# Loads in order of use, early weight splits, late maxima and a ring of two in a perceiver block

## What was changed

wk moves from the second load queue (ScalarE's) to the first (SyncE's), between the first context block and wq; x and the small part of the table stay on the second. The list ORDER is changed: each maximum group of keys comes sooner, the groups ("M", 1, 2) and ("M", 1, 3) become four halves ("MH", ...) behind the first four steps, and ("MB", 1) comes behind the fifth. The score ring goes from three to two. ScalarE splits the value weights right behind the first block's keys, context blocks 2 and 3 together, and sums the rows of wo while the values are projected. There are 13 warming products instead of 11.

```diff
--- before.py
+++ after.py
@@ -107,15 +107,20 @@
     K = lambda n: [("K", c, n) for c in range(DC)]
     V = lambda *ts: [("V", t) for t in ts]
     M = lambda c, n: [("M", c, n)]
-    order = [("X",), ("K", 0, 0), ("QP",), ("K", 1, 0)] + K(1) + V(0, 1) + M(0, 0) + V(2, 3) + M(1, 0) + V(4)
-    order += M(0, 1) + K(2) + M(1, 1) + V(5, 6, 7) + M(0, 2) + K(3) + M(1, 2) + V(8, 9, 10) + M(0, 3)
-    order += V(11, 12) + M(1, 3) + [("UP",), ("MB", 0), ("MB", 1)]
-    return order + [("S", s) for s in range(len(STEPS))]
+    order = [("X",), ("K", 0, 0), ("QP",), ("K", 1, 0)] + K(1) + M(0, 0) + V(0, 1) + M(1, 0) + V(2)
+    order += M(0, 1) + V(3, 4) + K(2) + M(1, 1) + V(5, 6, 7, 8) + M(0, 2) + K(3) + V(9, 10) + M(0, 3)
+    order += V(11, 12) + [("UP",), ("MB", 0)]
+
+    late = [[("MH", n, f)] for n in (2, 3) for f in range(2)] + [[("MB", 1)]]
+    for s in range(len(STEPS)):
+        order += [("S", s)] + (late[s] if s < len(late) else [])
+    return order
 
 
 ORDER = project_order()
 M_GROUPS = [i for i in ORDER if i[0] == "M"]
-SC = 3
+M_HALVES = [(c, n, f) for _, c, n in M_GROUPS for f in range(2)] + [(1,) + i[1:] for i in ORDER if i[0] == "MH"]
+SC = 2
 PR = 3
 HALF = HC // 2
 
@@ -254,6 +259,11 @@
         att_ps, ot_ps, kt_ps = bank[1], bank[2][:, P:2 * P], bank[2][:, 2 * P:4 * P]
         logits_ps, experts_ps, wgt_ps, fold_ps = bank[2], bank[4:8], bank[3], bank[1]
 
+        def max_banks(c, n, f):
+
+            at = 4 + 2 * (f if ("M", c, n) in M_GROUPS else 1)
+            return banks[:, at:at + 2]
+
         block = ctx.enter_context(nc.Block())
 
 
@@ -266,6 +276,7 @@
                 sp.dma_start(raw[:, :, c], io["ctx_t"][:, c].rearrange("(c p) t -> p c t", p=P)).then_inc(ctx_loaded[n], 16)
 
             load_context(0)
+            sp.dma_start(wkv[:, :, 0:D], io["wk"].rearrange(by_rows, p=P)).then_inc(wk_loaded, 16)
             sp.dma_start(wq[:], io["wq"].rearrange(by_rows, p=P)).then_inc(wq_loaded, 16)
             load_context(1)
             sp.dma_start(wkv[:, :, D:2 * D], io["wv"].rearrange(by_rows, p=P)).then_inc(wv_loaded, 16)
@@ -395,7 +406,7 @@
 
 
             pe.wait_ge(warm_ready, 1)
-            keep_clock(11, what=warm)
+            keep_clock(13, what=warm)
 
             def turn_x():
                 pe.wait_ge(first_loaded, 16)
@@ -448,24 +459,19 @@
                 if t % 2 or t == NT - 1:
                     ins.then_inc(v_full, 1)
 
-            def m_free(i, half):
-
-                if i:
-                    pe.wait_ge(m_taken, 2 * (i - 1) + half + 1)
-
-            def max_scores(c, n):
+            def max_scores(c, n, f, before):
 
                 pe.wait_ge(qbd_ready, c + 1)
                 pe.wait_ge(khi_ready, DC * n + c + 1)
-                for g in range(PAIRS):
-                    if g % 2 == 0:
-                        m_free(M_GROUPS.index(("M", c, n)), g // 2)
+                i = M_HALVES.index((c, n, f))
+                if i >= before:
+                    pe.wait_ge(m_taken, i - before + 1)
+                for g in (2 * f, 2 * f + 1):
                     at = slice(g * PAIR, (g + 1) * PAIR)
-                    ins = pe.matmul(m_bank[g][:, 0:width(n)],
+                    ins = pe.matmul(max_banks(c, n, f)[:, g % 2, 0:width(n)],
                                     qbd_hi[at, c, 2 * g:2 * g + 2, :].rearrange("p h q -> p (h q)"),
                                     k_hi[at, c, cols(n)], start=True, stop=True)
-                    if g % 2:
-                        ins.then_inc(m_full, 1)
+                ins.then_inc(m_full, 1)
 
             def spread_max(c):
 
@@ -487,8 +493,6 @@
                     pe.wait_ge(v_ready, NP)
                 elif s == 1:
                     pe.wait_ge(m_taken, 2 * len(M_GROUPS) - 1)
-                elif s == 2:
-                    pe.wait_ge(m_taken, 2 * len(M_GROUPS))
                 if s >= SC:
                     pe.wait_ge(p_ready, s - SC + 1)
 
@@ -533,6 +537,7 @@
             def project_bias():
 
                 pe.wait_ge(bias_ready, 1)
+                pe.wait_ge(m_taken, len(M_HALVES))
                 for i, part in enumerate((bv_wo_hi, bv_wo_lo)):
                     pe.matmul(out_ps[:, 0:DM + 1], ones[:], part[:], start=(i == 0), stop=True, skip_group_check=True)
 
@@ -564,7 +569,10 @@
                 elif item[0] == "V":
                     project_v(item[1])
                 elif item[0] == "M":
-                    max_scores(*item[1:])
+                    for f in range(2):
+                        max_scores(*item[1:], f, 2)
+                elif item[0] == "MH":
+                    max_scores(1, *item[1:], 1)
                 elif item[0] == "MB":
                     spread_max(item[1])
                     if item[1] == 0:
@@ -578,7 +586,6 @@
                     if s + SC < len(STEPS):
                         score(s + SC)
                     if s == len(STEPS) - 3:
-                        pe.wait_ge(p_ready, len(STEPS) - 2)
                         project_bias()
                         project_out(0)
             halves = [slice(f * NQ, (f + 1) * NQ) for f in range(2)]
@@ -691,7 +698,6 @@
         def _(act):
             act.dma_start(x_in[0:NQ, :], io["x"]).then_inc(x_loaded, 16)
             act.dma_start(const[:, 0:C_FIRST], io["table"][:, 0:C_FIRST]).then_inc(first_loaded, 16)
-            act.dma_start(wkv[:, :, 0:D], io["wk"].rearrange("(c p) n -> p c n", p=P)).then_inc(wk_loaded, 16)
             act.preload_act_table_set("natural_log_exp_and_others")
 
             turns = [0]
@@ -745,17 +751,24 @@
                     keep_k_hi(*item[1:])
                     if item == ("K", 1, 0):
                         split_hi(1)
-                    elif item == ("K", 0, 1):
                         act.wait_ge(wv_loaded, 16)
                         act.activation(w_hi[:, :, D:2 * D], wkv[:, :, D:2 * D], ACT.Copy).then_inc(vhi_ready, 1)
-                    elif item[1] == 1 and item[2] + 1 < NCH:
-                        split_hi(item[2] + 1)
+                    elif item == ("K", 1, 1):
+                        split_hi(2)
+                        split_hi(3)
                 elif item[0] == "QP":
                     keep_q()
                 elif item[0] == "V" and (item[1] % 2 or item[1] == NT - 1):
                     keep_v(item[1] // 2)
-                elif item[0] == "MB":
-                    keep_max(item[1])
+                    j = item[1] // 2 - 3
+                    if j >= 0:
+                        if j == 0:
+                            act.wait_ge(wo_loaded, 16)
+                        else:
+                            act.wait_ge(wo_summed, j)
+                        sum_rows(wo_pad, j, wo_mean[:, j:j + 1], wo_summed)
+                elif item == ("MB", 0):
+                    keep_max(0)
                 elif item[0] == "S":
                     s = item[1]
                     p = STEPS[s][1]
@@ -765,20 +778,15 @@
                         act.wait_ge(pv_done, s - PR + 1)
                     act.activation(probs[s % PR][0:r, :, 0:n].rearrange("p h t i q -> p h t (i q)"),
                                    s_bank[0:r, s % SC * 2:s % SC * 2 + 2, 0:n * HALF * NQ].rearrange("p h (t i) -> p h t i", t=n), ACT.Exp, scale=DH ** -0.5).then_inc(p_ready, 1)
-                    if 2 <= s < 6:
-                        if s == 2:
-                            act.wait_ge(wo_loaded, 16)
-                        else:
-                            act.wait_ge(wo_summed, s - 2)
-                        sum_rows(wo_pad, s - 2, wo_mean[:, s - 2:s - 1], wo_summed)
-                    elif 7 <= s < 11:
-                        if s == 7:
+                    if s < 4:
+                        if s == 0:
                             act.wait_ge(wol_loaded, 16 * 2)
                             act.wait_ge(wo_summed, 4)
                         else:
-                            act.wait_ge(wol_summed, s - 7)
-                        i = s - 7
-                        sum_rows(wo_lat[i // 2], i % 2, wo_mean[:, 4 + i:5 + i], wol_summed)
+                            act.wait_ge(wol_summed, s)
+                        sum_rows(wo_lat[s // 2], s % 2, wo_mean[:, 4 + s:5 + s], wol_summed)
+                    elif s == 5:
+                        keep_max(1)
 
             def token_scale(L, src, factor, eps):
 
@@ -884,14 +892,13 @@
                 dve.wait_ge(q_split, 1)
                 dve.tensor_tensor(q_lo[:], q_f[:], q_hi[:].bitcast(F32), ALU.subtract).then_inc(q_split, 1)
 
-            def keep_max(c, n):
-                i = M_GROUPS.index(("M", c, n))
-                for f in range(2):
-                    dve.wait_ge(m_full, 2 * i + f + 1)
-                    dve.tensor_reduce(maxima[:, c, 2 * f:2 * f + 2, n], banks[:, 4 + 2 * f:6 + 2 * f, 0:width(n, real=True)],
-                                      AX.X, ALU.max).then_inc(m_taken, 1)
-                if n == NCH - 1:
-                    dve.wait_ge(m_taken, 2 * i + 2)
+            def keep_max(c, n, f):
```

(24 more changed lines are left out.)

## What the kernel has to compute

```python
def _L0_xattn_ref(q, k, v, Wq, bq, Wk, bk, Wv, bv, Wo, bo):
    qh = _split_heads(q @ Wq + bq)
    kh = _split_heads(k @ Wk + bk)
    vh = _split_heads(v @ Wv + bv)
    scores = jnp.einsum('bhsd,bhtd->bhst', qh, kh) / np.sqrt(D_K)
    attn = jax.nn.softmax(scores, axis=-1)
    out = jnp.einsum('bhst,bhtd->bhsd', attn, vh)
    out = out.transpose(0, 2, 1, 3).reshape(B, S, D_MODEL)
    return out @ Wo + bo

x = x + _L0_xattn_ref(_layernorm(x), ctx_1024, ctx_1024, Wq, bq, Wk, bk, Wv, bv, Wo, bo)
x = x + _L0_attn_ref(_layernorm(x), ...)   # two latent / local attention layers
x = x + _L0_ffn_ref(_layernorm(x), ...)    # top-1 of 8 experts
```

## Baseline

| | |
|---|---|
| time, median of 3 runs | 110.9 us (110.51 to 111.1) |
| profiled execution | 110.78 us |
| span of the slowest core (core 6) | 109.0 us |
| spans of the eight cores | 106.7 to 109.0 us |
| mean granted clock of the cores | 0.905 to 0.979 |
| PE busy | 92.2 us (85%) |
| DVE, ACT, POOL busy | 41.5, 41.6, 36.8 us |

### Its profile

One profiled execution on the slowest core, in us unless ns is written; L12 is line 12 of the kernel. 1 busy time (PEld: TensorE's weight loads), 2 busy tenths in 40 slices (PEclk: granted clock), 3 DMA queues, 4 the chain that ended last, 5 costly groups with the idle time before them and its releaser, 6 DMA issues.

```text
span 109.0 us, 2474 instructions; the slowest of 8 cores (106.7 to 109.0 us)
## 1 busy us (share of the span) xinstructions
PE 92.2 (85%) x1049; PEld 64.0 (59%) x1049; DVE 41.5 (38%) x100; ACT 41.6 (38%) x93; POOL 36.8 (34%) x56
## 2 busy tenths in 40 slices
PE   6920985929999989899759999997998999899990
PEld 2300874809868867689658888884453536354530
DVE  0211434240468795988040006000637124313831
ACT  1330123450222724232199859761065217313120
POOL 3002005716000399000000099989997006003000
PEclk9997555555599999999999999999999999999999
DMA  2999977999200000000000000000000000000001
GB/s 20 216 229 297 276 118 233 342 341 318 102 3 6 0 0 0 0 0 6 3 0 6 0 6 3 6 6 0 0 6 0 0 0 3 0 6 0 0 0 24
DMA packets 4651, 7.02 MB, mean 64 GB/s; under 512 B 344, under 2 KB 4384, under 8 KB 4384
## 3 DMA queue, kind: packets, MB, share of 16 engines
q1 hardware_dynamic: 4144, 6.46, 20.8%
q10 hardware_dynamic: 496, 0.40, 1.5%
HBM read 6.80 MB, written 0.07 MB: 63 GB/s over the span
## 4 chain that ended last, share of the span: by engine, by line
PE 57%; DVE 11%; POOL 10%; DMA 8%; ACT 7%; issue 3%; ACTq 1%; DVEq 0%; POOLq 0%
PE banks L432 13%; DMA wkv<-wk_dram 8%; PE banks L446 7%; PE banks L394 5%; PE banks L503 5%; DVE maxima L891 4%; PE banks L674 3%; POOL wo_pad L352 3%; PE banks L464 3%; POOL bv_part L360 3%; PE banks L528 2%; ACT k_hi L726 2%; PE banks L543 2%; POOL bv_wo L361 2%; PE banks L657 2%
## 5 line engine op out<-in xcount | busy, mean ns | idle before, releaser
L891 DVE TENSOR_REDUCE maxima<-banks 128x2 f32<-128x896 f32 (+2 forms) x16 | 14.9, 986 | 5.7 <-PE banks L464 5.6
L301 POOL TENSOR_TENSOR ctx_lo<-raw,ctx_hi 128x448 fp32r<-128x448 f32 (+2 forms) x6 | 6.7, 1133 | 29.1 <-ACT ctx_hi L711 29.1
L766 ACT ACTIVATE probs<-banks 128x1024 f32<-128x1024 f32 (+1 forms) x14 | 13.3, 966 | 3.2 <-PE banks L513 3.0
L394 PE MATMUL banks<-ident_b 128*128 128x512 bf16 x43 | 12.2, 381 | 0.0
L726 ACT ACTIVATE k_hi<-banks,const 128x448 fp32r<-128x448 f32 (+2 forms) x8 | 4.8, 596 | 16.1 <-PE banks L432 16.1
L446 PE MATMUL banks<-w_hi,ctx_hi 128*128 128x256 f32 (+1 forms) x26 | 9.0, 348 | 2.1 <-DVE w_lo L913 2.1
L528 PE MATMUL banks<-probs,v 128*17 128x64 f32 (+1 forms) x416 | 8.3, 220 | 1.7 <-ACT probs L766 1.7
L432 PE MATMUL banks<-ctx_hi,w_hi 128*128 128x448 f32 (+2 forms) x16 | 6.1, 473 | 4.2 <-DVE w_hi L859 2.8
L877 DVE SCALAR_TENSOR_TENSOR k_lo<-banks,const,k_hi 128x448 fp32r<-128x448 f32 (+2 forms) x8 | 5.1, 635 | 9.0 <-ACT k_hi L726 9.0
L528 PEld LDWEIGHTS banks<-probs,v 128*17 128x17 f32 (+1 forms) x416 | 6.1, 97 | 3.8 <-DVE banks L923 1.9
L446 PE MATMUL banks<-w_lo,ctx_hi 128*128 128x256 f32 (+1 forms) x26 | 8.3, 319 | 0.0
(11 more groups left out here) (173 smaller groups left out, 179.0 us busy)
## 6 DMA issues: line engine op xcount, KB each, us to landing
ew<-expert_w_dram SPq DMA_DIRECT2D x1, 2048.0 KB, 14.5
raw<-ctx_t_dram SPq DMA_DIRECT2D x2, 448.0 KB, 9.6
wo_pad<-wo_dram SPq DMA_DIRECT2D x1, 512.0 KB, 12.4
raw<-ctx_t_dram SPq DMA_DIRECT2D x1, 449.0 KB, 11.6
lqkv<-l_wqkv_dram SPq DMA_DIRECT2D x1, 384.0 KB, 13.5
raw<-ctx_t_dram SPq DMA_DIRECT2D x1, 256.0 KB, 3.8
wq<-wq_dram SPq DMA_DIRECT2D x1, 256.0 KB, 5.5
wkv<-wk_dram ACTq DMA_DIRECT2D x1, 256.0 KB, 8.6
```

Source lines behind the costliest of these rows:

```text
L301: pool.tensor_tensor(ctx_lo[:, e, c], raw[:, e, c], ctx_hi[:, e, c].bitcast(F32), ALU.subtract).then_inc((lo0_ready, lo1_ready)[e], 1)
L394: pe.matmul(idle, what[:], what[:].unsqueeze(1).to_broadcast([P, 4, P]), start=True, stop=True)
L766: act.activation(probs[s % PR][0:r, :, 0:n].rearrange("p h t i q -> p h t (i q)"), s_bank[0:r, s % SC * 2:s % SC * 2 + 2, 0:n * HALF * NQ] ...
L891: dve.tensor_reduce(maxima[:, c, 2 * f:2 * f + 2, n], banks[:, 4 + 2 * f:6 + 2 * f, 0:width(n, real=True)], AX.X, ALU.max).then_inc(m_take ...
```

## Measured

Faster: a run takes 8.1% less time than it did.

The kernel takes 101.67 us (101.07 to 102.34) against 111.0 us (110.51 to 111.62) before: ratio 0.919, 95% interval 0.910 to 0.928. The range was 97.0 to 104.8 us around 101.3. The profiled execution took 102.34 us, with spans of 95.9 to 100.5 us; the slowest core is core 5.

The account below looks back on a forecast made before the run. Until the first attention step, a chain through an often idle TensorE bounds the kernel, then TensorE itself. Waits of 2.7 + 2.13 + 1.69 + 0.58 = 7.1 us and 2.5 us of clock, off 110.9, give 101.3 us, range 97.0 to 104.8.

Parts of the forecast that it names:

- The start: First key projection: wk as second transfer of the first queue lets it start near 8.4 instead of 11.1, 2.7 us.
- The value weights: Value projection: splitting the value weights before the second block of keys removes TensorE's wait of 2.13 us.
- The clock: Early half-clock period: closed gaps and 13 warming products give back 0 to 6.3 us; 2.5 us taken.
- The attention steps: First weighted sum: a ring of two and the second maxima spread after the fifth step remove 1.69 us of waiting.
- the moved products come back between the steps: Attention steps: maxima products moved from ahead of the first weighted sum run between steps instead; no size given.
- The bias: Bias after the steps: wo's row sums about 15 us earlier keep GpSimd's chain from holding it, 0.58 us.
- The way to the other side: Attention steps: two score buffers make TensorE wait out every exponential, 13.5 us in all, ending at 114.8 us; given little.

## Looking back

### Why the prediction was right, and where it was not

**The main cause.** The kernel went from 111.0 to 101.67 us chiefly because TensorE no longer waits for the key weights wk and no longer for the low part of the value weights, and because its clock comes back sooner without these waits. With these two put back and all else as changed, the kernel took 108.93 us, so they are 7.3 of the 9.3 us. The rest of the change brought about 2 us: with the late maxima and the ring of two put back the kernel took 103.20 us, 1.5 more, and the wait of 0.58 us before the bias is gone. The new order of the early maxima groups was not put back alone, so what it brings by itself is not shown.

**The start: right.** The forecast was that wk, as second transfer of the first queue, would let the first key product start 2.7 us sooner. It started 2.9 us sooner (11.14 to 8.21 in the median of the cores), and wk put back alone gave 104.67 us, 3.0 more. On the slowest core it came at 9.00 instead of the forecast 8.4, 2.1 us sooner than on the slowest core before (11.13), since the small table landed at 7.49 us and held the normalization of x.

**The value weights: right in size.** The forecast was that the wait of 2.13 us for their low part would go, as they are split ahead of the second block of keys. It is gone on six of the eight cores (0.29 us stay on one, and 0.58 on the one that kept its full clock), and with the split put back alone the wait was 1.8 us in the median (0.5 us of other products now stand ahead of it), the time 105.24 us. That is 3.6 over the changed kernel, twice the wait. The other half is clock, lost on the slowest core: it went from its first key product to the third key block in 21.4 us instead of 17.7, at a mean granted clock of 0.901 over its span against 0.930.

**The clock: about right in size, one of its reasons wrong.** 2.5 us were put down for it, out of at most 6.3 us, which is half of the 12.5 us that the old kernel spent at half clock from 17.45 us on. That bound was read wrongly: the wait of 2.13 us lies in those 12.5 us and costs nothing in clock, and the work at half clock between 11 and 17.45 us was left out. On the slowest core before, the third key block began 21.61 us behind the first key product:

```profile
11.13 0.77 PE L432 MATMUL banks<-ctx_hi,w_hi 128*128 128x256 f32 x2 [2.78 <-DVE w_hi L859]
...
32.74 0.68 PE L432 MATMUL banks<-ctx_hi,w_hi 128*128 128x448 f32 x2
```

On the slowest core after, it began 17.71 us behind it (9.00 to 26.71). Of the 3.9 us between the two, 2.13 are the wait and, by difference, 1.8 are clock; in the median of the cores the stretch fell by 3.3 us, which leaves 1.2 for the clock. The times give more: with both early parts put back the time rose by 7.3 us, while the plain waits are 2.9 + 1.8 = 4.7. The 2.6 us between are a difference too, and not all of it need be clock, since the slowest core also differs in its start; in the medians of the spans the two kernels lie 5.3 us apart.

That the clock can give back this much is shown apart: with 19 warming products the first key product started as before and the kernel took 99.26 us. The Trainium skill, "TensorE: Matmul & The Clock Gate", section "Part 1: The HAM clock gate", gives this gate the two states 1.2 and 2.4 GHz, set by how busy TensorE has been recently. The traces agree: but for the slices in which it turns, the granted clock on the pages is half or full; a record of two key products of 448 columns took 0.95 us at half and 0.58 us at full, and products put into the idle time raised the lowest mean clock of a core from 0.930 to 0.982. But the prediction also counted on 13 warming products instead of 11, and these did nothing: with 11 the kernel took 101.56 us.

**The attention steps: wrong, made good by an omission.** The prediction booked 1.69 us for the first weighted sum, which would no longer wait behind three scores and a second spread of maxima, and 0.58 us for the bias: 2.3 us in this stretch. Both waits did go but for 0.26 us, 2.0 us in all, and yet from the first spread to the bias TensorE took 25.85 us before and 25.86 after. The failed step is "the moved products come back between the steps", which was given no price. Two groups of maxima products that stood ahead of the spread, 0.8 us, came back as four pairs at 0.40 us each, 1.6 us; the second spread waits 0.21 us for the last maxima; and with the ring of two the third score stands between two weighted sums, where a score takes 1.14 us from its start to that of the next piece, instead of right behind the second, where it took 0.94: 0.2 us. These make the 2.0 us.

Put down as saved ahead of the spread was nothing, yet the stretch from the third key block to the spread fell from 15.82 to 13.49 us. Of this, 0.8 us is products moved out, and about 1.5 us is what two maxima groups no longer lose where VectorE still held half of their banks. Before, each waited 0.32 us in its middle, and its two pairs ran one after the other, 0.4 us more. This is the first of them on core 6:

```profile
38.12 0.47 PE L464 MATMUL banks<-k_hi,qbd_hi 32*128 32x448 f32 x2
38.90 0.47 PE L464 MATMUL banks<-k_hi,qbd_hi 32*128 32x448 f32 x2 [0.32 <-DVE maxima L891]
39.31 0.68 PE L432 MATMUL banks<-ctx_hi,w_hi 128*128 128x450 f32 x2
```

It took 1.19 us, and after the change 0.57, with one more tile of values ahead of it. As it took 0.57 us with the late maxima put back too, its gain comes from that place in the order. The second took 1.18 us before and 0.41 after, and 1.91, waits included, with the late maxima put back, so its gain is the doing of the late maxima.

The two errors nearly cancel, 2.3 us booked that did not come against 2.3 us that came unbooked, and that the forecast of 101.3 lies so near to 101.67 is in part this luck. With the late maxima and the ring of three put back, the kernel took 103.20 us; the trace gives 2.2 us later to the spread and 0.6 us less from there to the bias, so the late part is worth 1.6 us, all of it ahead of the steps.

**The bias: right.** The forecast was that the row sums of the output weights, taken earlier, would let GpSimd finish the bias in time. In the kernel with the late maxima put back the row sums stayed early and the stretch to the bias was 25.22 us, against 25.85 before: 0.6 us, the wait of 0.58 us that was forecast.

**The way to the other side: did not come.** If two score buffers had made TensorE wait out every exponential, the time would have been 114.8 us. TensorE waited for them 0.3 us in all, as the code makes the weighted sum ahead of each score wait for the same exponential.

**What stays open.** How the 2.6 us of clock divide between the two early parts is not settled: wk put back alone cost 3.0 us, no more than its wait, the split put back alone cost 1.8 us beyond its wait in the time of the slowest core and nothing in the median of the cores, and the eight cores of one execution differ by several microseconds.

### What to carry to other kernels

Look first for what TensorE waits for in the first quarter, and order the loads and small conversions so that it waits once: here two waits of 2.9 and 1.8 us were worth 7.3 us in the metric, since the slowest core also lost clock over them. When work is moved behind a wait, price it in its new form, and follow the path from one fixed mark to the next on all cores; gaps that close (1.43 and 0.58 us) can be paid back in full in the same stretch. Before adding filler products, try more than two: 2 gave nothing, 8 gave 2.3 us.

### What the runs showed of the hardware that was not expected

- Products of 32 rows each on four row groups overlap so well that four take no longer than two: 0.41 us for four of 450 columns, 0.40 for a pair of 448, from the first start to that of the next piece. Splitting a group of four in halves doubled its cost on TensorE. The Trainium skill, "TensorEngine Tiling (Array Packing)", section "Key Properties", states that different tiles can execute in parallel, and the rows agree.
- The clock's fall differs from core to core in one execution of one program: with the split put back alone, core 1 was granted 1.000 and took 96.8 us, core 0 was granted 0.901 and took 103.7.
- Six more warming products, which ended just before the transposes, drew the spans from 95.9 to 100.5 us together to 96.3 to 97.3 us. In the metric of the slowest core, this evenness counts as much as speed.
